# ScalarE writes the attention mask into PSUM for every score, in a five-layer graph-attention kernel

### Which function is being tuned?

```python
# x: (32, 256, 256) float32, adj: (32, 256, 256) int32
def one_head(x, adj, Wq, Wk, Wv, Wo, bo, gamma, beta):          # layers 0 and 4
    Q, K, V = x @ Wq, x @ Wk, x @ Wv
    sc = jnp.einsum('bld,bmd->blm', Q, K) * scale
    sc = jnp.where(adj == 0, -jnp.inf, sc)
    w = jax.nn.softmax(sc, axis=-1)
    y = x + jnp.einsum('blm,bmd->bld', w, V) @ Wo + bo
    return layer_norm(y, gamma, beta)

def eight_heads(x, adj, ...):                                   # layer 1
    q, k, v = ((x @ W + b).reshape(b, n, H, HD) for each of q, k, v)
    scores = jnp.einsum('bnhd,bmhd->bhnm', q, k) * scale
    scores = jnp.where((adj == 0)[:, None, :, :], -jnp.inf, scores)
    attn = jax.nn.softmax(scores, axis=-1)
    h = jnp.einsum('bhnm,bmhd->bnhd', attn, v).reshape(b, n, d) @ Wo + bo
    return layer_norm(h + x, gamma, beta)

def edges(x, adj, Wq, bq, Wk, bk, Wc, g, b):                    # layers 2 and 3
    scores = einsum(x @ Wq.T + bq, x @ Wk.T + bk) / SCALE
    attn = softmax(where(adj == 0, -1e10, scores)), zero where adj == 0
    return layer_norm(x + (attn @ x) @ Wc.T, g, b)
```

### What does the change do?

ScalarE copies the mask into PSUM in all cases, and TensorE's 96 mask products are gone: 64 for layers 0 and 4 of 32 graphs, 32 for head 0. The set `LAID` of layers that take the copy grows from (2, 3) to (0, 2, 3, 4). The step `lay -1` is new: it copies the mask for head 0 as soon as VectorE has read q and k out of the banks (`qk_lo_made`). The steps `relay 0` and `relay 4` come to life; they wait for `g_made`, that is for VectorE's g_lo, which is also what the score waited for before. All the lists of orders of all engines are new in their sequence, for start, steady period and end; of VectorE and GpSimd the set of effective steps is the same. `relay` and `score` have the same text in both kernels:

The diff, of the orders only the steady ones of TensorE and ScalarE:

```diff
--- before.py
+++ after.py
@@ -17,7 +17,7 @@
 EPS = 1e-5
 LO = 32
 FIRST = 1
-LAID = (2, 3)
+LAID = (0, 2, 3, 4)
 
 F32 = mybir.dt.float32
...
 ORDERS = {
     "PE": steps_of("""
-y0 turn 0, o1 head_score 0, o0 probs 1, z1 turn 3, o0 attend 1, z1 project 3, o1 head_score 1, z1 values 3
-z1 score 3, y0 project 0, y0 values 0, o1 head_score 2, o0 turn 2, z1 probs 3, y0 score 0, o1 head_output 0
-z1 attend 3, o1 head_score 3, o0 project 2, o1 head_output 1, y0 probs 0, o0 values 2, o1 head_score 4
-y0 attend 0, o0 score 2, z1 turn 4, o1 head_output 2, o0 probs 2, o1 head_score 5, o1 head_output 3
-z1 project 4, y0 turn 1, o0 attend 2, o1 head_score 6, y0 project 1, z1 values 4, z1 score 4, o1 head_output 4
-o0 turn 3, y0 values 1, o1 head_score 7, o1 head_output 5, z1 probs 4, o0 project 3, y0 head_score 0
-z1 attend 4, y1 turn 0, o0 score 3, o0 values 3, y0 head_score 1, o1 head_output 6, y1 values 0
-o1 head_output 7, o0 probs 3, y1 project 0, y0 head_score 2, o0 attend 3, o1 probs 1, y0 head_output 0
-y1 score 0, y0 head_score 3, o1 attend 1, o0 turn 4, y0 head_output 1, y1 probs 0, y0 head_score 4, o0 project 4
-y1 attend 0, y0 head_output 2, y0 head_score 5, o1 turn 2, o0 values 4, y0 head_output 3, o1 project 2
+y0 turn 0, o0 probs 1, z1 turn 3, o0 attend 1, z1 project 3, o1 head_score 1, z1 values 3, z1 score 3
+y0 project 0, o1 head_score 2, o0 turn 2, z1 probs 3, y0 values 0, y0 score 0, o1 head_output 0
+o1 head_output 1, o1 head_score 3, z1 attend 3, o0 project 2, y0 probs 0, o1 head_score 4, o0 values 2
+o0 score 2, y0 attend 0, o1 head_score 5, z1 turn 4, o0 probs 2, o1 head_output 2, o1 head_output 3, o0 attend 2
+z1 project 4, y0 turn 1, o1 head_score 6, z1 values 4, y0 project 1, z1 score 4, o0 turn 3, o1 head_output 4
+o1 head_score 7, y0 values 1, z1 probs 4, o1 head_output 5, o0 project 3, z1 attend 4, y1 turn 0
+y0 head_score 0, o0 values 3, o0 score 3, y1 values 0, o1 head_output 6, y0 head_score 1, o0 probs 3
+o1 head_output 7, y1 project 0, o0 attend 3, y0 head_score 2, y0 head_output 0, o1 probs 1, y1 score 0
+o1 attend 1, y0 head_score 3, o0 turn 4, y1 probs 0, y0 head_output 1, o0 project 4, y0 head_score 4
+o0 values 4, y0 head_output 2, o1 turn 2, y0 head_score 5, y1 attend 0, y0 head_output 3, o1 project 2
 y0 head_score 6, o1 values 2, o1 score 2, y1 turn 1, o0 score 4, y0 head_score 7, y0 head_output 4
-y0 head_output 5, o1 probs 2, y1 project 1, o1 attend 2, o0 probs 4, y0 head_output 6, y1 values 1
-y0 head_output 7, o0 attend 4
+y0 head_output 5, o1 probs 2, y1 project 1, o1 attend 2, o0 probs 4, y1 values 1, y0 head_output 6
+y0 head_output 7, o0 attend 4, y1 head_score 0
 """, AGES),
...
     "ACT": steps_of("""
-z0 score 4, z0 probs 4, o1 values 1, o0 probs 1, y0 turn 0, z1 turn 3, o1 head_exp 0, o1 lay 0, z1 project 3
-z1 relay 3, o1 head_exp 1, z1 values 3, o1 lay 1, y0 project 0, z1 score 3, y0 values 0, o0 turn 2, z1 probs 3
-o1 head_exp 2, o1 lay 2, y0 score 0, o1 head_exp 3, y0 probs 0, o1 lay 3, o0 project 2, o0 relay 2, o0 values 2
-o1 head_exp 4, z1 turn 4, o0 score 2, o1 lay 4, o0 probs 2, o1 head_exp 5, y0 turn 1, o1 lay 5, z1 project 4
-y0 project 1, o1 head_exp 6, o1 lay 6, z1 values 4, o0 turn 3, z1 score 4, y0 values 1, z1 probs 4
-o1 head_exp 7, o0 project 3, o0 relay 3, y0 head_exp 0, y1 turn 0, y0 lay 0, o0 values 3, o0 score 3
-y0 head_exp 1, o0 probs 3, y0 lay 1, y1 project 0, y0 head_exp 2, o1 probs 1, y0 lay 2, y1 values 0, y1 score 0
-y0 head_exp 3, o0 turn 4, y0 lay 3, y1 probs 0, y0 head_exp 4, y0 lay 4, o0 project 4, o1 turn 2, y0 head_exp 5
-y0 lay 5, o0 values 4, o1 project 2, o1 relay 2, y0 head_exp 6, o1 values 2, y1 turn 1, y0 lay 6, o1 score 2
-y0 head_exp 7, o1 probs 2, y1 project 1
+o0 lay 5, z1 project 2, z1 relay 2, o0 head_exp 6, z1 values 2, o0 lay 6, o1 turn 1, z1 score 2, o0 head_exp 7
+z1 probs 2, o1 project 1, z0 score 4, z0 probs 4, o1 lay -1, o1 values 1, o0 probs 1, y0 turn 0, z1 turn 3
+o1 head_exp 0, o1 lay 0, z1 project 3, z1 relay 3, o1 head_exp 1, z1 values 3, o1 lay 1, z1 score 3
+y0 project 0, o0 turn 2, z1 probs 3, y0 relay 0, o1 head_exp 2, o1 lay 2, y0 values 0, y0 score 0, o1 head_exp 3
+o1 lay 3, o0 project 2, y0 probs 0, o0 relay 2, o1 head_exp 4, o0 values 2, o1 lay 4, o0 score 2, z1 turn 4
+o0 probs 2, o1 head_exp 5, o1 lay 5, y0 turn 1, z1 project 4, o1 head_exp 6, z1 relay 4, y0 project 1
+z1 values 4, o1 lay 6, o0 turn 3, z1 score 4, y0 values 1, z1 probs 4, o1 head_exp 7, y0 lay -1, o0 project 3
+y1 turn 0, o0 relay 3, y0 head_exp 0, o0 values 3, y0 lay 0, o0 score 3, o0 probs 3, y0 head_exp 1, y1 project 0
+y0 lay 1, y1 relay 0, y1 values 0, o1 probs 1, y0 head_exp 2, y0 lay 2, y1 score 0, o0 turn 4, y0 head_exp 3
+y0 lay 3, y1 probs 0, o0 project 4, y0 head_exp 4, y0 lay 4, o0 values 4, o1 turn 2, o0 relay 4, y0 head_exp 5
 """, AGES),
...
@@ -744,14 +747,11 @@
                 u, dst, q = use(s, i), two(s, 0), r // 2
                 if r % 2 == 0:
                     pe.wait_ge(stacked[s][q % 2], u * 128 + 64 * (q // 2) + 64)
-                if r == 0:
-                    pe.matmul(bank[s][0][:, :], identb[:, :], mask[s][:, :, :].rearrange("p c n -> p (c n)"), start=True, stop=False)
-                else:
-
-                    pe.wait_ge(mask_laid[s], u * (HEADS - 1) + r)
+
+                pe.wait_ge(mask_laid[s], u * HEADS + r + 1)
                 for c in range(C):
                     mm = pe.matmul(dst[:, c, :], stack[s][:, q % 2, 0, r % 2, c * P:(c + 1) * P],
-                                   stack[s][:, q % 2, 1, r % 2, :], start=False, stop=(c == C - 1), skip_group_check=(r > 0))
+                                   stack[s][:, q % 2, 1, r % 2, :], start=False, stop=(c == C - 1), skip_group_check=True)
                 mm.then_inc(head_scored[s], 1)
 
             def head_output(s, i, r):
@@ -854,7 +854,10 @@
 
             def lay_mask(s, i, r):
 
-                act.wait_ge(head_exp[s], use(s, i) * HEADS + r + 1)
+                if r < 0:
+                    act.wait_ge(qk_lo_made[s], 2 * use(s, i) + 2)
+                else:
+                    act.wait_ge(head_exp[s], use(s, i) * HEADS + r + 1)
                 act.activation(two(s, 0), mask[s][:, :, :], ACT.Copy).then_inc(mask_laid[s], 1)
 
             for s in range(SLOTS):
```

More of the change, by code:

```diff
@@ L84 @@
[L84 to L88, removed]
@@ L99 @@
[L99 to L103, removed]
@@ L104 @@
[L104 to L118, removed]
@@ L119 @@
-a0 inverse 4, a0 attend 4, b1 values 1, b1 head_score 0, b1 head_output 0, a0 stats 4, a1 turn 3, a0 mean 4
+a1 mask 0, a0 prep 0, a0 turn 0, a0 mask 0, a1 turn 0, a0 prep 1, a0 project 0, a0 prep 2, a0 split 0
+a0 score 0, a0 prep 3, a0 probs 0, a0 inverse 0, a0 prep 4, a0 attend 0, a0 stats 0, a0 mean 0, a1 project 0
+a1 values 0, a0 norm 0, a0 prep 5, a0 turn 1, a0 prep 6, a0 project 1, a1 split 0, a1 score 0, a0 prep 7
+a0 head_score 0, a1 probs 0, a1 inverse 0, a0 values 0, a0 values 1, a0 prep 8, a0 head_score 1, a0 prep 9
@@ new lines @@
+a0 head_score 2, a0 prep 10, a0 head_score 3, a0 head_output 0, a1 attend 0, a1 stats 0, a1 mean 0
+a0 head_output 1, a0 head_score 4, a0 prep 11, a0 head_score 5, a0 prep 12, a0 head_score 6, a0 head_output 2
+a1 probs 1, a0 head_output 3, a1 norm 0, b1 mask 0, a0 head_score 7, a1 turn 1, b0 mask 0, b0 turn 0
+a1 project 1, a0 head_output 4, a0 head_output 5, b0 project 0, a0 head_output 6, b1 turn 0, a0 head_output 7
+a1 values 1, a1 head_score 0, b0 score 0, b1 project 0, a0 attend 1, a1 head_score 1, a0 stats 1, a0 mean 1
@@ new lines @@
+a1 head_score 2, a0 norm 1, b0 split 0, a1 head_score 3, a1 head_output 0, a0 turn 2, b1 split 0, b0 probs 0
+b1 score 0, b0 inverse 0, a1 head_output 1, a1 head_score 4, b0 attend 0, a0 score 2, b0 stats 0
+a1 head_output 2, b0 mean 0, b1 values 0, b0 values 0, a1 head_score 5, a0 split 2, b0 norm 0, a1 head_output 3
+a0 probs 1, a1 head_output 4, a0 probs 2, a0 inverse 2, b0 turn 1, a1 head_score 6, a0 attend 2, a0 stats 2
+a0 mean 2, b0 project 1, a0 norm 2, a1 head_score 7, a0 project 2, b0 probs 1, a0 turn 3, b0 head_score 0
@@ new lines @@
+a1 head_output 5, a1 head_output 6, a0 project 3, b1 inverse 0, b0 values 1, a0 score 3, a0 split 3
+b0 head_score 1, b1 probs 0, a0 inverse 3, b0 head_output 0, a0 probs 3, a1 head_output 7, a0 attend 3
+b0 head_score 2, a0 stats 3, a0 mean 3, a0 norm 3, a1 attend 1, b0 head_score 3, a0 turn 4, a1 stats 1
+a1 mean 1, b0 head_output 1, b0 head_score 4, a0 project 4, a1 norm 1, b1 attend 0, b0 head_output 2
+b0 head_score 5, a1 turn 2, b1 stats 0, b0 head_output 3, b1 mean 0, b0 head_output 4, b0 head_score 6
@@ L120 @@
+b1 norm 0, a1 score 2, a1 split 2, b1 turn 1, b0 head_score 7, b0 head_output 5, a0 split 4, a0 score 4
+a1 inverse 2, a1 probs 2, b1 project 1, a1 attend 2, a1 stats 2, a0 probs 4, a1 mean 2, b0 head_output 6
+b0 head_output 7, a1 norm 2, a0 inverse 4, b1 head_score 0, a0 attend 4, b1 head_output 0, b1 values 1
+a0 stats 4, a1 turn 3
 """, ENDS),
     "ACT": steps_of("""
```

(99 more changed lines are left out.)

223 lines of the change are left out of this document (98 added, 125 removed).

### Where does the old version spend its time?

How to read it: one execution, slowest core, us unless ns; L and a number is a source line. 1 busy time by engine, 2 the same in 40 slices (tenths; PEclk the granted TensorE clock), 3 DMA queues, 4 the chain that set the end, 5 groups by cost and what they waited for, 6 DMA issues and landing times.

```text
span 1454.5 us, 32128 instructions
## 1 busy us (share of the span) xinstructions
PE 1319.1 (91%) x11200; PEld 1230.4 (85%) x11200; DVE 1266.4 (87%) x3123; ACT 1074.6 (74%) x2657; POOL 966.9 (66%) x935
## 2 busy tenths in 40 slices
PE   7787999999999999999999999999999999999774
PEld 6676988988998898899898899889888989988663
DVE  6776899999999999999999999998999999899753
ACT  1477787887887787787778788777878878777621
POOL 1266667677777767676776767777676777777541
PEclk9798999999999999999999999999999999999986
DMA  6466375554747475575656546574646547565400
GB/s 192 116 125 134 81 142 102 125 121 98 158 98 138 101 134 118 109 144 108 144 96 136 115 107 127 110 153 95 142 98 124 120 102 158 96 124 100 83 3 27
DMA packets 339840, 167.42 MB, mean 115 GB/s; under 512 B 280672, under 2 KB 311008, under 8 KB 339680
## 3 DMA queue, kind: packets, MB, share of 16 engines
q1 hardware_dynamic: 339680, 165.37, 55.5%
HBM read 22.69 MB, written 8.39 MB: 21 GB/s over the span
## 4 chain that ended last, share of the span: by engine, by line
PE 61%; DVE 23%; ACT 8%; issue 5%; DMA 1%; SPq 1%; POOL 0%; DVEq 0%; POOLq 0%
PE bank L625 15%; PE bank L626 13%; PE bank L627 13%; DVE bank L1054 4%; PE bank L753 3%; DVE stats L1062 3%; PE bank L723 3%; PE bank L663 3%; PE bank L737 2%; DVE y L1079 2%; PE bank L708 2%; PE bank L769 2%; ACT prob L823 2%; DVE head_max L1086 2%; DVE neg_max L1016 2%
## 5 line engine op out<-in xcount | busy, mean ns | idle before, releaser
L850 ACT ACTIVATE p<-bank,head_max 128x256 f16<-128x256 f32 x512 | 214.3, 472 | 72.6 <-DVE head_max L1086 70.3
L1188 POOL TENSOR_TENSOR p<-xt,p 128x512 f16<-128x512 f32 x128 | 149.4, 1167 | 133.9 <-ACT xt L852 129.8
L1188 POOL TENSOR_TENSOR p<-prob,p 128x512 f16<-128x512 f32 x128 | 149.2, 1166 | 129.7 <-PE bank L770 91.9
L1194 POOL TENSOR_TENSOR rstd<-var_eps,half 128x2 f32<-128x2 f32 x160 | 113.6, 710 | 157.9 <-DVE var_eps L1073 149.6
L1153 POOL TENSOR_TENSOR xres<-xres,row_b 128x512 f32<-128x512 f32 x160 | 204.8, 1280 | 12.6
L1151 POOL TENSOR_TENSOR xres<-y,row_g 128x512 f32<-128x512 f32 x160 | 205.3, 1283 | 7.2 <-DVE y L1079 7.2
L1086 DVE TENSOR_REDUCE head_max<-bank 128x2 f32<-128x512 f32 x256 | 174.5, 682 | 33.1 <-PE bank L753 30.1
L625 PE MATMUL bank<-v,xt_hi 128*128 128x256 f32 x512 | 154.0, 301 | 16.7 <-DVE xt_lo L1030 16.1
L625 PE MATMUL bank<-xt_hi,wh_qk 128*128 128x256 f32 x512 | 155.5, 304 | 9.3 <-DVE xt_lo L974 5.9
L1079 DVE TENSOR_SCALAR y<-bank,mean_var,rstd 128x256 f32<-128x256 f32 x320 | 156.2, 529 | 6.1 <-POOL rstd L1194 5.9
L626 PE MATMUL bank<-g_hi,xt_hi 128*128 128x256 f32 x512 | 146.7, 286 | 0.0
(11 more groups left out here) (166 smaller groups left out, 4868.1 us busy)
## 6 DMA issues: line engine op xcount, KB each, us to landing
stack<-parts SPq DMA_DIRECT2D x512, 128.0 KB, 2.5
xin<-in_x SPq DMA_DIRECT2D x32, 256.0 KB, 3.1
adj_sb<-in_adj SPq DMA_DIRECT2D x32, 256.0 KB, 3.2
out<-xres SPq DMA_DIRECT2D x32, 256.0 KB, 2.4
p_t<-p SPq DMA_TRANSPOSE x256, 3.1
xt<-in_weights SPq DMA_DIRECT2D x8, 256.0 KB, 3.0
prob<-in_weights SPq DMA_DIRECT2D x7, 256.0 KB, 3.8
row_g<-in_rows SPq DMA_DIRECT2D x5, 128.0 KB, 3.0
```

Of the source, the lines that this page charges most:

```text
L850: act.activation(p16[s][:, r % 2, c, 0, :], two(s, 0)[:, c, :], ACT.Exp, bias=head_max[s][:, r // 2, c, r % 2:r % 2 + 1])
L1188: pool.tensor_tensor(p16[s][:, r % 2, :, 1, :], p32[s][r % 2][:, :, :], p16[s][:, r % 2, :, 0, :], ALU.subtract).then_inc(head_lo[s], 1)
```

### How long did it take before?

| | before |
|---|---|
| time, median of 3 runs | 1459.77 us (1457.22 to 1462.36) |
| the profiled execution | 1456.36 us, span 1454.5 us |
| TensorE matmul busy | 1319.1 us (91%) |
| VectorE busy | 1266.4 us (87%) |
| ScalarE busy | 1074.6 us (74%) |
| GpSimd busy | 966.9 us (66%) |
| chain that ended last | PE 61%, DVE 23%, ACT 8%, issue 5% |

### What happened to the run time?

The edit saved 0.62% of the run time.

The changed kernel takes 1448.33 us (median of 7 runs, 1446.31 to 1452.07) beside 1457.22 us (7 runs) for the kernel before: a ratio of 0.9938 with a 95% interval of 0.9917 to 0.9959, some 9 us or 0.6% faster. The profiled execution took 1447.11 us, with a span of 1445.3 us. Measured again beside one of the experiments, it took 1448.41 us, a ratio of 0.9919 (0.9893 to 0.9945); that is the median of five executions, as a sixth took 3636 us and is not counted.

What follows compares the result with a forecast made beforehand. TensorE, 95% busy in the steady stretch, was taken to bound the kernel, VectorE close behind. Of 22 us of products 13 count, new orders zero: 1459.8 - 13 = 1447 us, 8 in 10 between 1428 and 1466.

Steps and rivals of the forecast that it cites:

- The products are 22 us of TensorE's queue, 0.23 us each: On TensorE: the 96 mask products taken away occupy 0.23 us each back to back, 22 us or 1.5% of the span.
- About 60% of it is real, 13 us: On TensorE: of the 22 us freed, about 60% shortens the kernel, as VectorE is a quarter of the chain: 13 us.
- The copies fit into ScalarE's room and cost nothing: On ScalarE: 96 copies of about 0.6 us, 58 us, lift its steady busy share from 80% to about 84%, room enough.
- The new orders at zero: In the engines' lists: reordering to place the copies counts zero, though one exchange can cost or give 10 us over 16 pairs.
- The way to the other side: Before 64 scores: unhidden 0.6 us ScalarE copies cost 38 us less 22 gained, about 1468 us; slower given 0.15.
- Head 0's copy under the DMA: On ScalarE: the first head's mask copy fits under the stack DMA for which TensorE waits; no separate size given.

### Why was the prediction right, and which of its terms were not?

The main cause of the 0.6%: TensorE no longer makes the 96 mask products, which with the new orders is worth 11 us, half of their time in its queue. With the new orders, leaving the 96 masks out altogether took the kernel from 1455 to 1443 us, 11 us by the ratios to the kernel before; writing them by ScalarE cost 4 to 6 us of it again; the new orders alone had given 4 us. Minus 4, minus 11, plus 4 to 6 makes 9 to 11 us of gain, beside the 9 and 12 us that the changed kernel measured in its two comparisons. These are three steps of one path and share their runs, so that the sum closes by itself; it tells the sizes and is no test of them.

**The time and the direction.** Forecast were 1447 us and faster; measured were 1448.33 us. That the net is so near is partly luck: the sum had the products' worth 2 us too high and two other terms at zero, the new orders (4 us gained) and the copies (4 to 6 us lost), which nearly offset each other.

**The products are 22 us of TensorE's queue, 0.23 us each: right.** The trace of the kernel before has a product start at 617.98 us and the second 256-column product behind it at 618.33, which is 0.23 us for the mask product and 0.12 for the other. The Trainium skill, "TensorE: Matmul & The Clock Gate", section "Wait — 56ns, not 53.3ns?", has 215.7 ns from start to start for 512 columns at the full clock, by which the 96 would be an estimated 20.7 us. The trace's 0.23 us lie some 0.01 us above that distance, at full granted clock. The mean duration of 382 ns would have given 37 us.

**About 60% of it is real, 13 us: nearly right, for the new orders alone.** There it was 11 us, half. In the old orders it was 6 us, a quarter. An undisturbed period (one pair of graphs in the steady stretch, where nothing runs late) shortened by 0.7 us in the new orders and by 0.3 us in the old. The 60% was taken from the shares of one chain, and these runs show that the worth depends on the orders as well. Why it does is not settled. In the old orders TensorE waited 21.6 us for VectorE to read the low part of v out of its bank (the profile calls it g_hi), and still 21.4 us when the products were gone, so that this wait did not take up the freed time. The wait for the stack DMA grew from 2.6 to 5.2 us and that for the heads' mask copies from 3.4 to 4.8, which is a part only.

**The copies fit into ScalarE's room and cost nothing: missed by 4 to 6 us, uncertain in size, as the intervals of the kernels with and without the copies touch.** ScalarE had 20% idle and rose from 80% to 84% as forecast. But the copy is bound to a point of time on both sides: it must follow VectorE's last read of the bank and precede the scores. In the new lists ScalarE stood idle 12.3 us for VectorE ahead of these copies, which holds up what stands behind them. TensorE itself waited only 1.0 us for them in the steady stretch. By which way the copies cost their 4 to 6 us is not shown.

**The new orders at zero: missed, within the 10 us of margin that were given.** Alone, with all products kept, they gave 4 us (1455.11 us, ratio 0.9970). They removed the wait of 21.6 us for VectorE just named, though other waits for VectorE rose by 12 us. They also brought waits for DMA: those of TensorE's weight loads, for the stacks and the transposes, were 4.1 us before, 15.9 us with the new orders alone and 19.3 us in the changed kernel.

**The way to the other side, 1468 us if the copies are not hidden.** Its own sum does not come out: 38 us less 22 are 16, and with the 1459.8 us of before that is 1476 us. The mechanism is real. With the old orders and the copies put in by hand, the kernel took 1541 us, with TensorE waiting 1 us for each of the copies of layers 0 and 4, and 1496 us with those copies moved forward, since then the next heads waited. So the same 96 copies cost 42 to 87 us over the masks left out in the old orders and 4 to 6 us in the new ones. Both placements were made by hand in ScalarE's list alone, and a better one in the old orders is not ruled out. The price named, 0.6 us per score, was too low: an in-order list passes a late step on to all behind it.

**Head 0's copy under the DMA: it fits there, and by the times it carried the gain; why is open.** With head 0's product put back, and the copies of layers 0 and 4 kept, the kernel took 1456.62 us (ratio 0.9972), no less than with all products. With only head 0 copied and the 64 products of layers 0 and 4 back it took 1449.00 us (ratio 0.9928), the time of the changed kernel. The reading at hand is that the product stood behind the wait for the stack DMA and ahead of the first scores, so that its time came on top of each late DMA, whereas a copy is made while the DMA runs. The traces bear out a part of it at most. In the steady stretch TensorE's weight loads waited for a stack DMA 15 times with the product and 14 times with the copy (10.6 and 9.0 us). 15 products of 0.23 us are 3.4 us, and the runs differ by 5 to 8 us. No run put the product ahead of the wait, and none took the DMA's lateness away.

**What stays open:** the periods give another account than the times. An undisturbed period has 0.92 us of products of layers 0 and 4 and 0.46 us of products of head 0. The copies of layers 0 and 4 shorten it by 0.2 to 0.3 us (83.0 to 82.8 with head 0's product, 82.8 to 82.5 with its copy), and head 0's copy does so by the same 0.2 to 0.3 us. The 14 periods together took 1163.9 and 1163.3 us in the two profiles of the changed kernel, 1168.3 us with only head 0 copied, 1171.3 us with only layers 0 and 4 copied and 1169.3 us with all products in the new orders. So in the steady stretch the copies of layers 0 and 4 are worth 4 to 5 us once head 0 is copied too, and the ends take this away again. Behind the steady stretch, from VectorE's reciprocal for the last pair of graphs on, the kernel with only head 0 copied took 119.6 us at a granted clock of 0.88, the changed kernel 121.6 us at 0.85 and 126.6 us at 0.82. There are one or two profiles of each kernel, and whether the clock at the end follows from the change is not shown.

### What carries over to other kernels?

Time taken from the busiest engine is worth only a part of itself, and how much depends on the order of the steps: here the same 22 us were worth 6 us in one order and 11 us in another. Moving work to an engine with idle time is free only if the work has slack on both sides; a short copy between a producer and a consumer on two other engines, in an in-order list, can cost many times its length. An instruction that stands behind a DMA wait and doesn't need the DMA's data is a candidate to move first: here the 32 such products carried the gain by the measured times, though the traces do not show that the wait was the reason. And where records of an instruction are missing from a trace, its time appears as a wait of the next one; the weight loads show the wait without it.
